# Sparse attention over gathered keys: adjacency bits in the key rows, mask and scores on TensorE in quarters, records made earlier

## The diff under test

- In the first stage ScalarE turns each adjacency tile into zeros and ones, VectorE packs eight queries to a byte in three steps, and the bits are stored behind k and v of each key (the row grows from 1028 to 1156 words). `attend` gathers only this row; VectorE picks the tile's two words out of it.
- The mask is no longer transposed and added by VectorE: four matmuls of the mask (bf16) with a scaled identity start the sums in PSUM. The scores follow as 8 products of 64 x 64 quarters of the array instead of 4 of the whole, and the products with v as 16 of half the array instead of 8. The zero half of q goes. ScalarE's exponentials read PSUM.
- Padding slots get a key index out of bounds and are not fetched. Six items make a round instead of four; keys are transposed three items ahead, scores made two ahead.
- The item table is summed between the last projection matmuls instead of behind them, and of the decoding 83 of 90 steps are left. Weights of the last stage load at the end of the first one; the last of them load in four parts during `attend`.

```diff
+BYTES = QT // 8
+WORDS = BYTES // 4
+KVX = KVW + T * WORDS
-NB = 4
+NB = 6
...
-        SUMS = {10 * (n + 1) + 6: n for n in range(NG)}
+        SUMS = {10 * (n + 1) + (4 if n + 1 < NG else 2): n for n in range(NG)}
+        PAST = {85: 0, 86: 1, 89: 2}
+        PAST_READ = {88: 0, 90: 1, 92: 2}
+        FLAGS = [[t for t in range(T) if max(0, -(-(4 * t - 17) // 3)) == n] for n in range(NG * CHUNKS)]
...
+            sp.wait_ge(bits_done, T)
+            sp.dma_start(kv_tab[:, KVW:KVX].bitcast(I32).rearrange("(p b) f -> p b f", b=B),
+                         bits[:, :, :, :].rearrange("p b t n -> p b (t n)").bitcast(I32)).then_inc(bits_out, 16)
...
+            pool.wait_ge(bits_done, T)
+            for buffer in zero:
+                pool.memset(buffer, 0.0).then_inc(zero_set, 1)
+            pool.wait_ge(zero_set, len(zero))
...
+            def items(n):
+                lo, hi = TILES[n]
+                pe.wait_ge(past_done, 1)
+                if n == 2:
+                    pe.wait_ge(tile_read, 1)
+                pe.matmul(l_ps[:, 1 - n % 2, 0:hi - lo], ones[0:T, :], past[:, lo:hi], start=True, stop=True).then_inc(tile_sum, 1)
...
-            pe.wait_ge(past_done, 1)
-            for n, (lo, hi) in enumerate(TILES):
-                if n:
-                    pe.wait_ge(tile_read, n)
-                pe.matmul(l_ps[:, 1, 0:hi - lo], ones[0:T, :], past[:, lo:hi], start=True, stop=True).then_inc(tile_sum, 1)
...
-            act.wait_ge(w_in, 16 * 5)
             for n in range(3):
+                act.wait_ge(w_in[n], 16)
                 act.activation(w_high[n][:, :, :], w[n][:, :, :], ACT.Copy).then_inc(w_high_done, 1)
...
+            def flags(n):
+                for t in FLAGS[n]:
+                    act.wait_ge(own_done, 2 * t + 2)
+                    if t >= 2:
+                        act.wait_ge(bits_done, t - 1)
+                    act.activation(flag[t % 2][:, :, :], adj[:, t % ADJ, :, :].bitcast(U32), ACT.Sign).then_inc(flag_done, 1)
...
+            def add_own(t):
                 dve.wait_ge(adj_in[t % ADJ], t // ADJ * 16 + 16)
-                dve.tensor_reduce(red[:, t // TQ % 2, t % TQ, :], adj[:, t % ADJ, :, :], AX.X, ALU.max, apply_absolute_value=True)\
-                   .then_inc(red_done, 1)
+                rows = adj[:, t % ADJ, :, :].rearrange("p b q -> p (b q)")
+                for h in range(2):
+                    diagonal = rows[:, h * B:h * B + (B - 1) * (QT + 1) + 1:QT + 1]
+                    dve.tensor_scalar(diagonal, diagonal, own_half[:, t, h:h + 1], None, op0=ALU.add).then_inc(own_done, 1)
+            def pack(t):
+                x = flag[t % 2]
+                pairs, fours = x[:, :, 0:QT // 2], x[:, :, 0:QT // 4]
+                dve.wait_ge(flag_done, t + 1)
+                dve.scalar_tensor_tensor(pairs, x[:, :, QT // 2:QT], 2.0, x[:, :, 0:QT // 2], op0=ALU.mult, op1=ALU.add)\
+                   .then_inc(pairs_done, 1)
+                dve.wait_ge(pairs_done, t + 1)
+                dve.scalar_tensor_tensor(fours, pairs[:, :, QT // 4:QT // 2], 4.0, pairs[:, :, 0:QT // 4], op0=ALU.mult, op1=ALU.add)\
+                   .then_inc(fours_done, 1)
+                dve.wait_ge(fours_done, t + 1)
+                dve.scalar_tensor_tensor(bits[:, :, t, :], fours[:, :, BYTES:2 * BYTES], 16.0, fours[:, :, 0:BYTES], op0=ALU.mult, op1=ALU.add)\
+                   .then_inc(bits_done, 1)
...
+            links_from, LINKS = at, 83
...
-            def load_adj(it):
+                                               in_offset=bass.IndirectOffsetOnAxis(ap=index.bitcast(U32), axis=0), **bounds)
+            def load_kv(it):
                 wait_alone(pool, passed, (rec_in[it.b], it.uses))
-                for c in range(CK):
-                    gather(adj[it.b][:, c, :], adj_tab, rec[it.b][:, REC_ADJ + c:REC_ADJ + c + 1]).then_inc(adj_in[it.b], 16)
-            def load_kv(it):
-                if not it.first:
+                if it.reused(NB):
                     wait_alone(pool, passed, (pv_done, (it.i - NB + 1) * U))
                 for c in range(CK):
-                    gather(kv[it.b][:, c, :], kv_tab, rec[it.b][:, REC_K + c:REC_K + c + 1]).then_inc(kv_in[it.b], 16)
+                    gather(kv[it.b][:, c, :].bitcast(I32), kv_tab.bitcast(I32), rec[it.b][:, REC_K + c:REC_K + c + 1],
+                           bounds_check=N - 1, oob_is_err=False).then_inc(kv_in[it.b], 16)
...
+            def scores(it):
+                r = it.b % R2
+                pe.wait_ge(maskT_done, (it.i + 1) * CK)
+                pe.wait_ge(q_in[it.b % R3], it.use(R3) * 16)
+                pe.wait_ge(tr_read, (it.i + 1) * U)
+                if it.reused(R2):
+                    pe.wait_ge(p_done, (it.i - R2 + 1) * U)
+                for c in range(CK):
+                    for j in range(U):
+                        pe.matmul(s_ps[:, r, j, :].rearrange("p (u k) -> p u k", k=KEYS)[:, :, c * P:(c + 1) * P],
+                                  maskT[r][:, c, :, :].rearrange("p n q -> p (n q)"), ident_b[:, :].unsqueeze(1).broadcast_to([P, HB, P]),
+                                  start=c == 0, stop=False, skip_group_check=True)
+                for u in range(HB):
+                    for j, n in ((0, 0), (1, 1), (0, 1), (1, 0)):
+                        of, to, c = slice(j * DK, (j + 1) * DK), slice(n * QT, (n + 1) * QT), 2 * u + n
+                        mm = pe.matmul(s_ps[to, r, j, u * KEYS:(u + 1) * KEYS], qT[it.b % R3][of, c, :], kT[r][of, c, :],
+                                       start=False, stop=True, tile_position=(j * DK, n * QT),
+                                       skip_group_check=True)
                 mm.then_inc(s_done, 1)
...
+            def values(it):
+                if it.reused(1):
                     pe.wait_ge(o_done, it.i)
-                for n in range(HB * CK):
-                    j, c = n // CK, n % CK
-                    at = D + (u * HB + j) * VW
-                    mm = pe.matmul(o_ps[:, u, j * VW:(j + 1) * VW], pT[:, u, n, :], kv[it.b][:, c, at:at + VW],
-                                   start=c == 0, stop=c == CK - 1)
-                mm.then_inc(pv_done, 1)
+                for j in range(U):
+                    pe.wait_ge(pT_read, it.i * U + j + 1)
+                    for u in range(HB):
+                        for c in range(CK):
+                            for n in range(2):
+                                to = slice(n * QT, (n + 1) * QT)
+                                at = D + (2 * u + n) * VW + j * DK
+                                mm = pe.matmul(values_of(j * HB + u)[to, :], pT[:, j, u * CK + c, to], kv[it.b][:, c, at:at + DK + 1],
+                                               start=c == 0, stop=c == CK - 1, tile_position=(0, n * QT))
+                    mm.then_inc(pv_done, 1)
...
             def step(it):
-                nxt = it.ahead(1)
-                tr(nxt, 0)
-                tr(nxt, 1)
+                keysT(it.ahead(3), 0)
                 probT(it, 0)
-                tr(nxt, 2)
-                scores(nxt, 0)
                 probT(it, 1)
-                scores(nxt, 1)
-                values(it, 0)
-                values(it, 1)
-            for n in range(TR):
-                tr(Item(0, 0), n)
-            for u in range(U):
-                scores(Item(0, 0), u)
+                keysT(it.ahead(3), 1)
+                scores(it.ahead(2))
+                values(it)
...
+                act.activation(alpha[it.b][:, :], mdiff[it.b][:, :], ACT.Exp, scale=SCALE).then_inc(alpha_done, 1)
+                if it.reused(R2):
+                    act.wait_ge(pT_done, (it.i - R2 + 1) * U)
+                for j in range(U):
+                    for u in range(HB):
+                        m = j * HB + u
+                        ins = act.activation(s[it.b % R2][:, m, :], s_ps[:, it.b % R2, j, u * KEYS:(u + 1) * KEYS], ACT.Exp,
+                                             bias=negm[it.b][:, m:m + 1], scale=SCALE)
+                    ins.then_inc(p_done, 1)
...
-                dve.wait_ge(adj_in[it.b], it.uses * CK)
-                if not it.first:
-                    dve.wait_ge(tr_done, (it.i - NB) * TR + 1)
-                twice = lambda ap: ap.rearrange("p (j q) -> p j q", q=QT)
+                dve.wait_ge(kv_in[it.b], it.uses * CK)
+                if it.reused(1):
+                    dve.wait_ge(maskT_done, it.i * CK)
+                tile = dve.value_load(it_tile[0:1, bass.ds(it.i, 1)], min_val=0, max_val=(T - 1) * WORDS)
                 for c in range(CK):
-                    dve.scalar_tensor_tensor(twice(maskT[it.b][:, c, :]), twice(iota[:, :]), rec[it.b][:, REC_REL + c:REC_REL + c + 1].bitcast(F32),
-                                             adj[it.b][:, c, :].unsqueeze(1).broadcast_to([P, 2, QT]),
-                                             op0=ALU.is_equal, op1=ALU.add).then_inc(chain, 1)
+                    words = kv[it.b][:, c, bass.ds(KVW + tile, WORDS)].bitcast(I32)
```

(124 more changed lines are left out.)

409 lines of the change are left out of this document (204 added, 205 removed).

## The program it belongs to

```python
mask = adj.astype(float32) + eye(4096)
q = (h @ Wq.T + bq).reshape(n, 8, 64)          # k and v alike
scores = einsum('nhd,mhd->hnm', q, k) / sqrt(64)
scores = where(mask[None] == 0, -1e9, scores)
ctx = einsum('hnm,mhd->nhd', softmax(scores, -1), v).reshape(n, 512)
h1 = layer_norm(h + ctx @ Wo.T + bo, ln1_g, ln1_b)
ff = relu(h1 @ W1.T + b1) @ W2.T + b2          # 512 -> 2048 -> 512
return layer_norm(h1 + ff, ln2_g, ln2_b)
```

## Where the time went without the edit

| what | value |
|---|---|
| measured | 2367.5 us median of 3 (2367.49 to 2374.45) |
| the profiled execution | 2368.34 us, span 2366.5 us |
| busy, share of the span | PE 88%, PEld 77%, DVE 63%, ACT 45%, POOL 31% |
| memory traffic | 399.37 MB, mean 169 GB/s |
| first matmul of the records' user, `attend` | 396.09 us |

### Its profile

How to read it: one execution, slowest core, us unless ns; L and a number is a source line. 1 busy time by engine, 2 the same in 40 slices (tenths; PEclk the granted TensorE clock), 3 DMA queues, 4 the chain that set the end, 5 groups by cost and what they waited for, 6 DMA issues and landing times. The chain is left out here.

```text
span 2366.5 us, 48352 instructions
## 1 busy us (share of the span) xinstructions
PE 2080.7 (88%) x13208; PEld 1827.1 (77%) x13208; DVE 1481.9 (63%) x4409; ACT 1072.1 (45%) x2529; POOL 730.1 (31%) x740
## 2 busy tenths in 40 slices
PE   4999950788888888888888888599999999999997
PEld 3777730687777888787888877488888888888887
DVE  6866545577777777777777776554455555445553
ACT  3333310566666666666666666432222232322332
POOL 1234412355655655655565654000000000000000
PEclk9999975899999999999999999699999999999999
DMA  8999934877777777777777777110000101100000
GB/s 321 422 398 369 352 105 154 274 233 230 236 233 232 235 229 237 232 233 231 230 231 230 237 229 205 40 34 28 27 27 29 34 27 38 33 27 27 27 18 19
DMA packets 179690, 399.37 MB, mean 169 GB/s; under 512 B 45536, under 2 KB 74848, under 8 KB 170688
## 3 DMA queue, kind: packets, MB, share of 16 engines
q0 software_dynamic: 60768, 187.62, 26.1%
q1 hardware_dynamic: 104272, 174.72, 21.6%
q10 hardware_dynamic: 14608, 36.49, 4.5%
HBM read 332.42 MB, written 66.33 MB: 168 GB/s over the span
## 5 line engine op out<-in xcount | busy, mean ns | idle before, releaser
L694 POOL DMA_INDIRECT att_adj<-in_adj_tab,att_rec x326 | 317.5, 974 | 435.5 <-DMA att_rec<-rec_tab 357.0
L1102 PE MATMUL ff_hid_ps<-ff_hT,ff_high 128*128 128x256 f32 x2048 | 371.4, 283 | 1.7 <-DVE ff_hT L1250 1.7
L753 PE MATMUL att_s_ps<-att_kT,att_qT 128*128 128x256 f32 x1288 | 349.9, 395 | 5.3 <-DMA att_qT<-q_tab 5.3
L694 POOL DMA_INDIRECT att_kv<-kv_tab,att_rec x324 | 309.6, 955 | 98.8 <-issue 94.2
L883 DVE CUSTOM_DVE_ANT_0 att_s<-att_s_ps,att_mask 128x256 f32<-128x256 f32 x644 | 247.8, 422 | 135.0 <-PE att_s_ps L753 71.4
L1102 PEld LDWEIGHTS ff_hid_ps<-ff_hT,ff_high 128*128 128x128 f32 x2048 | 321.1, 189 | 9.5 <-DVE ff_hT L1250 2.1
L1180 ACT ACTIVATE it_tile<-ff_hid_ps,ff_b 128x256 f32<-128x256 f32 x256 | 107.6, 471 | 476.9 <-PE ff_hid_ps L1102 476.9
L1118 PE MATMUL ff_w_ps<-ff_high,ff_hid 128*128 128x512 f32 x1024 | 323.1, 396 | 0.0
L742 PE MATMUL att_tr_ps<-att_ident,att_kv 128*128 128x128 f32 x1288 | 204.2, 282 | 130.2 <-ACT att_mask L805 111.6
L773 PEld LDWEIGHTS att_o_ps<-att_kv,att_pT 128*128 128x128 f32 x2560 | 311.1, 192 | 8.3
L773 PE MATMUL att_o_ps<-att_kv,att_pT 128*128 128x129 f32 x2560 | 311.7, 275 | 0.0
(11 more groups left out here) (199 smaller groups left out, 3079.0 us busy)
## 6 DMA issues: line engine op xcount, KB each, us to landing
qkv_adj<-in_adj_tab SPq DMA_DIRECT2D x64, 1024.0 KB, 13.1
att_qT<-q_tab SPq DMA_DIRECT2D x162, 256.0 KB
ctx_rows<-att_orun SPq DMA_DIRECT2D x160, 130.0 KB
kv_tab<-qkv_kv ACTq DMA_DIRECT2D x8, 2056.0 KB, 26.6
q_tab<-qkv_q ACTq DMA_DIRECT2D x8, 2048.0 KB, 35.1
ff_cx<-ctx_rows SPq DMA_DIRECT2D x64, 130.0 KB, 2.8
it_reset<-in_x SPq DMA_DIRECT2D x16, 512.0 KB, 3.4
out_rows<-ff_h SPq DMA_DIRECT2D x16, 512.0 KB, 2.8
```

The costliest lines, as they stand in the source:

```text
L694: return pool.indirect_dma_start(out=out, out_offset=None, in_=src, in_offset=bass.IndirectOffsetOnAxis(ap=index.bitcast(U32), axis=0))
L753: mm = pe.matmul(s_ps[:, u, j * KEYS:(j + 1) * KEYS], qT[it.b][:, c, :], kT[it.b][:, c, :], start=True, stop=True)
L1102: mm = pe.matmul(hid_ps[:, n % 2, j * RF:(j + 1) * RF], part(1, k)[:, i, f * P:(f + 1) * P], hT[l][:, i, :], start=(i, l, k) == todo[0], s ...
```

## Forecast, written ahead of the run

PE was taken to bound the attention's items, with a hole before them where it waits for VectorE's decoding: 2367 - 40 (hole) - 187 (items) = 2140 us, 2020 to 2270 in 8 of 10 cases.

## On the chip

New time over old: 0.9131, so faster.

| | before | after |
|---|---|---|
| measured | 2368.76 us (2367.49 to 2374.45) | 2165.49 us (2157.13 to 2167.62) |
| ratio | | 0.9131, 95% interval 0.9102 to 0.916 |
| profiled execution | 2368.34 us, span 2366.5 us | 2166.88 us, span 2165.1 us |

What follows compares the result with a forecast made beforehand.

Steps and rivals of the forecast that it cites:

- the hole between the first stage and the attention: PE idle from 330 to 390 us while VectorE decodes; decoding 25 us sooner, another 10 to 15 saved, 40 taken off.
- the items: Attention: 162 items at 5.3 us take 859 us instead of 160 x 6.54 = 1046, 187 us off.
- PE's terms: Attention, per item: scores 1.1 to 1.4 us, v 1.2 to 1.9, mask products 0.5, key and probability transposes about 1.2 each.
- The other way that it feared: Attention: quarter-array matmuls run one after another, the item takes 9 us, kernel near 2730 us; slower given 0.06.
- the bad case: Attention, quarters one after another: scores double to 4.3 us, v's products to 3.5, the item takes 9 us.
- PE bounds the item: Attention before: PE busy 5.8 of 6.54 us an item, the rest mostly its mask-copy wait; VectorE at 4.8 close behind.
- The forecast of 5.3 us: Attention: an item's period after the change, from PE work of 5.0 to 5.5 us with little waiting left.
- PE's wait for the mask copy: Attention before: 0.7 us an item, forecast to go together with the mask's transposes.
- Both have room: First stage: packing costs ScalarE and VectorE time, but both were said to have room for it.
- gathers and transfers stay below: Attention: GpSimd, with half of its gathers, stays below PE's period; DMA stood at 0.76 before, close behind PE.

## Looking back

### Why the prediction was right, and where steps of it were wrong

The forecast was 2140 us in a range of 2020 to 2270; measured were 2165 us, a ratio of 0.913. It took 40 us off for the hole between the first stage and the attention, and 187 us for the items. The traces show 16 us more for the hole and 217 us less for the items. The two misses, 56 and 30 us, cancel in part, so that the total came within 25 us is partly luck.

**The main cause.** The time was won in the attention: an item went from 6.62 to 5.20 us. Two things make that, and neither alone gives it. Scores, maxima and exponentials are now made with two items in flight. With scores put back to one item ahead, and key transposes and masks to two ahead, the same instructions took 6.82 us an item and the kernel 2422 us. And PE has less to do: 4.7 us an item in place of 5.8. With two of the mask products and all score products made twice, so that PE had 5.86 us of work again, the item took 5.87 us and the kernel 2282 us, 84 us under the kernel before in the same comparison (2366 us). The one-item-ahead run is not the old order, since the kernel before mixed two half items; that a lap through PE, VectorE and ScalarE sets the period with one item ahead is what its trace shows.

**Right: the size of PE's terms.** The forecast put the scores at 1.1 to 1.4 us if the quarters run side by side and v's halves at 1.2 to 1.9; the trace has 189.3/164 = 1.15 and 194.2/162 = 1.20. The other way that it feared, quarters one after another and 2730 us, did not come. In the trace four score matmuls of 64 x 64 start within 0.02 us, and the next four 0.21 to 0.25 us later. The Trainium skill, TensorEngine Tiling (Array Packing), Key Properties, says that different tiles of the array can load weights and multiply in parallel; that four of them overlap agrees. It is not shown that the scores owe this to different quarters: with the products of one quarter directly behind each other, four also start within 0.04 us, and the scores take the same 1.11 us. For v's products the order counts: 1.15 us with the halves in turn, 1.55 half by half.

**A sum that doesn't add up.** The forecast's own terms (scores, v, 0.5 for the mask products, 1.2 for each kind of transpose) give 5.2 to 6.2 us, not 5.0 to 5.5; those of the bad case give 10.7 us, not 9. The lines of the page after add up to 5.35 us an item (1.15, 1.20, 0.62 for the mask products, 1.33 and 1.05 for key and probability transposes). But the matmuls of neighbouring lines overlap, and PE is busy only 4.71 us of it.

**Wrong step 1: "PE bounds the item".** The forecast took the item from PE's work and let the waits vanish with the mask copy. Doing v's products half by half made PE busy 0.26 us longer an item, and the kernel took 2156 us, no more than the changed kernel; at the full granted clock its item grew by only 0.05 us. Without VectorE's load of the tile's place into a register, 1.0 us an item (the mask is then that of another tile), the median item fell from 5.06 to 4.60 us. The kernel took 2146 us, only some 10 to 20 us less, since more items took over 6 us. So VectorE's steps set most items, and no one engine sets the mean of 5.20 us. PE still waits 0.44 us an item in front of the mask products, partly for q, and in some of these items its clock falls as well (below). The forecast of 5.3 us came near by luck, for work that was 4.7 and waits that it had not counted.

**Wrong step 2: the lookahead was no term.** The forecast read PE's wait for the mask copy, 0.7 us an item, as the mask's own cost. In order of time in the kernel before:

```profile
904.03 0.38 PE L742 MATMUL att_tr_ps<-att_ident,att_maskT 128*128 128x128 f32 x2
...
904.82 0.20 ACT L817 ACTIVATE att_alpha<-att_mdiff 128x2 f32<-128x2 f32 x1 [0.92 <-DVEq L898]
904.93 0.89 ACT L819 ACTIVATE att_s<-att_s,att_negm 128x256 f32<-128x256 f32 x2
905.73 0.36 ACT L805 ACTIVATE att_mask<-att_tr_ps 128x256 f32<-128x256 f32 x1
...
906.14 0.66 PE L742 MATMUL att_tr_ps<-att_ident,att_kv 128*128 128x128 f32 x4 [0.85 <-ACT att_mask L805]
```

The mask was transposed by 904.41 and its copy takes 0.36 us, but ScalarE first waited for VectorE's maxima and then did the exponentials. So the wait was the end of a chain through PE, VectorE and ScalarE. The two items in flight, listed in the change, are what takes such a chain out of PE's way: without them PE waited 1.7 us an item for the exponentials directly (179.4 us in 105 items), and the kernel took 2422 us, where the same reading of PE's terms would have promised a gain.

**Wrong step 3: 40 us off for the hole.** The forecast let the decoding start 25 us sooner since the item table's matmuls moved forward, and took 10 to 15 us more for fewer steps and weights out of the way. Moving the table did help: before, the decoding began 15.7 us after the lists' loads were issued (319.1 and 334.8 us), now 3.0 us after (342.4 and 345.4). But the lists came 23 us later: the last adjacency tile is through at 312 us in place of 284, the last scatter is issued at 330.4 in place of 309.0. So the decoding starts 10.6 us later. From there to the storing of its records it takes 54.2 us in place of 48.3, although 83 of 90 steps are left: eight steps that overlap GpSimd's work take some 9 us longer than their like (below). From the storing to the first rescaling it is 31.9 us in place of 32.3, so the weights brought next to nothing.

"Both have room" judged the packing by busy shares. ScalarE takes its tiles in order with the q, k and v copies; PE waits for it 27.2 us near the start and again later. With the zeros that ScalarE waits for written sooner, PE's longest wait shrank to 22.6 us and the lists came only 2 us sooner (2159 us). The trace shows the delay growing along the stage: the 17th tile is through 12 us later than before, the 33rd 22, the last 28. A tile's transfer now waits until ScalarE has read the one whose buffer it takes. At the end ScalarE stands 12.5 us (from 284.1 to 296.6) for a part of x with the last tiles behind it. No run isolated which of this holds the lists back.

**Right: gathers and transfers stay below.** With the padding fetched again DMA's share rose to 0.87 and the kernel took 2190 us, some 25 to 30 us more. Gathering keys one item later changed nothing (2159 us).

### What to carry to other kernels

Before pricing an engine's smaller work, follow one item through all engines: if the lap of scores, maximum, exponentials and transposes closes within one period, the lap sets it, and a wait at its end is not that instruction's cost. Here less work and more items in flight had to come together: more items in flight with the old amount of work gave about half of the items' gain, the smaller work with one item ahead none. Busy times of neighbouring lines overlap, so their sum is not the engine's time. Work put into an in-order stream is judged by whom it keeps waiting, not by that engine's busy share.

### What the runs showed of the hardware

- Score products of the same quarter directly behind each other took 1.11 us, as in the mixed order; the products with v, half by half, went from 1.15 to 1.55 us. Why the one order costs nothing and the other does is open.
- PE's granted clock fell from its upper level (2.4 GHz) to its lower (1.2 GHz) eleven times during the items of the changed kernel, 41 us in all, each time around the end of a wait of PE in front of mask products. One case, in order of time:

```profile
510.82 0.61 PE L841 MATMUL att_s_ps<-att_ident_b,att_maskT 128*128 128x256 bf16 x4 [2.27 <-DMA att_qT<-q_tab]
511.36 1.71 PE L847 MATMUL att_s_ps<-att_kT,att_qT 64*64 64x256 f32 x16
```

The stretches around it (the clock stands behind the engines' busy times, 1.00 and then 0.50):

```profile
508.50:510.80 2.30, 0.05 (x1) 0.00 (x0) 1.17 (x5) 2.30 (x7) 0.99 (x1) 1.00 0.70 196
511.70:515.00 3.30, 3.30 (x49) 2.27 (x42) 1.52 (x3) 0.00 (x0) 0.00 (x0) 0.50 0.22 65
```

The scores of this item take 1.71 us, where others take 1.09. The 14 periods that touch the lower level are together some 24 us longer than as many others, waits included. In the kernel before, where PE waits 0.7 us in every item, the clock was low only during the first items (from 415 and 436 us). With mask and score products made twice PE never waits, and its clock didn't fall from the first rescaling to the last.

- VectorE stands still for 0.95 us or more while it loads the tile's place into a register, and the trace puts that down to the instruction before it; with the load left out 0.1 us is left. In order of time after (VectorE), the load and then a part of the decoding:

```profile
901.65 0.47 DVE L995 TENSOR_TENSOR att_orun<-att_orun,att_alpha 128x260 f32<-128x260 f32 x1
903.07 0.36 DVE L962 TENSOR_TENSOR att_hits<-kv,att_which 128x64 int32<-128x64 int32 x2 [0.95 <-DVE att_orun L995]
...
354.23 0.58 DVE L580 SCALAR_TENSOR_TENSOR qkv_adj<-qkv_adj 128x401 f32<-128x401 f32 x1
354.84 2.17 DVE L581 TENSOR_TENSOR qkv_adj<-qkv_adj 128x401 f32<-128x401 f32 x1
357.05 1.31 DVE L582 TENSOR_TENSOR qkv_adj<-qkv_adj 128x401 f32<-128x401 f32 x1
358.39 0.58 DVE L583 TENSOR_TENSOR qkv_adj<-qkv_adj 128x401 f32<-128x401 f32 x1
```

- The last four lines are decoding steps of one size. Two take 0.58 us, two 2.17 and 1.31 us. Of the 83 steps eight are longer than their like, and all eight overlap GpSimd's work: on the item table (351.4 to 362.9 us) or clearing buffers (371.6 to 384.3), where steps of 0.36 us took 1.54 to 2.14. Together they cost some 9 us; before, GpSimd did nothing during the decoding and no step was longer. Not every step during GpSimd's work is slowed: the last line, 0.58 us, falls into it too. The Trainium skill, GPSIMD Engine Reference, Specifications, lists GpSimd's memory interfaces as shared with VectorE, with contention when a VectorE instruction has two inputs there or runs in a two-port mode; the 2.17 and 1.31 us agree. That this is the cause was not tested by a run.
